# A cross-attention, encoder and decoder chain on one core: another order of the set-up's loads, separate tiles for norms and residuals, and a ring of four weight matrices

### What is the reference?

```python
def _L0_xattn_ref(query, key_value, Wq, bq, Wk, bk, Wv, bv, Wo, bo, ln_gamma, ln_beta):
    ...
    attn = jax.nn.softmax(scores, axis=-1)
    ctx = jnp.einsum('bhqk,bhkd->bhqd', attn, V)
    ctx = ctx.transpose(0, 2, 1, 3).reshape(b, lq, HID)
    out = ctx @ Wo + bo
    x = query + out
    mu = jnp.mean(x, axis=-1, keepdims=True)
    var = jnp.mean(jnp.square(x - mu), axis=-1, keepdims=True)
    return (x - mu) / jnp.sqrt(var + EPS) * ln_gamma + ln_beta
...
def _rel_bias(emb, qlen, klen):
    q = jnp.arange(qlen)[:, None]
    k = jnp.arange(klen)[None, :]
    rp = k - q
    bucket = jnp.where(rp < 0, jnp.minimum(-rp, MD - 1), jnp.minimum(rp, MD - 1) + MD)
    return emb[bucket].transpose(2, 0, 1)
...
x = src
x = x + _mha(_ln(x, enc_n1_s, enc_n1_b), _ln(x, enc_n1_s, enc_n1_b), enc_in_w, enc_in_b, enc_out_w, enc_out_b, eb)
h = _ln(x, enc_n2_s, enc_n2_b)
x = x + (jax.nn.relu(h @ enc_ff1_w.T + enc_ff1_b) @ enc_ff2_w.T + enc_ff2_b)
memory = x
...
y = tgt
yn = _ln(y, dec_n1_s, dec_n1_b)
y = y + _mha(yn, yn, dec_sa_in_w, dec_sa_in_b, dec_sa_out_w, dec_sa_out_b, sb)
y = y + _mha(_ln(y, dec_n2_s, dec_n2_b), memory, dec_ca_in_w, dec_ca_in_b, dec_ca_out_w, dec_ca_out_b, cb)
h = _ln(y, dec_n3_s, dec_n3_b)
y = y + (jax.nn.relu(h @ dec_ff1_w.T + dec_ff1_b) @ dec_ff2_w.T + dec_ff2_b)
return y
```

### Which lines change?

Set-up: `XT`, `CT`, `C` and `X` of the first sequence are loaded right behind the relative-bias inputs; the 128 x 256 output matrices used for the biases go to the hidden tile instead of the ring, so ring loads wait for no set-up product; the bias products use four score banks instead of two; ACT stores the lines, and its two feed-forward loads are issued behind them; the three groups of tables are issued one at a time, ahead of the 5th, 7th and 9th matrix. Passes: the ring has four slots instead of eight, with another order in SyncE's list; XE, XN and Y become two tiles each, and the encoder's output gets its own tile CF, so that waits for the one before refer to other steps.

```diff
 SP_ORDER = """
-    ldC/1 w.k.SA/1 ldX/1 w.o.ENC/1 w.q.SA/1 w.q.XA/0 w.v.SA/1 w.k.XA/0 w.o.CA/2 store/3 ldXT/0 ldCT/0 w.v.XA/0
-    w.k.CA/1 w.o.SA/1 w.k.ENC/0 w.q.ENC/0 w.o.XA/0 w.q.CA/1 w.v.ENC/0 w.v.CA/1
+    ldC/1 w.o.XA/1 ldX/1 w.q.CA/2 w.v.ENC/1 w.v.CA/2 w.o.ENC/1 w.k.SA/1 w.q.SA/1 store/3 ldXT/0 ldCT/0 w.q.XA/0
+    w.k.XA/0 w.v.SA/1 w.o.CA/2 w.v.XA/0 w.k.CA/1 w.o.SA/1 w.k.ENC/0 w.q.ENC/0
 """
 
 
 SP, SP_LAG = parse(SP_ORDER)
 MAX_LAG = max(lag for lags in (PE_LAG, ACT_LAG, DVE_LAG, POOL_LAG, SP_LAG) for lag in lags.values())
 
-N_GP, N_PAIR, N_SLOT, N_RING = 4, 2, 4, 8
+N_GP, N_PAIR, N_SLOT, N_RING = 4, 2, 4, 4
 
 
 
 exclusive((F1A, F2A), (F1B, F2B))
 for l in ("E1", "E2", "L0", "D1", "D2", "D3"):
     ordered(DVE, DVE_LAG, ("nx", l), ("ln", l), 1)
-ordered(POOL, POOL_LAG, ("add", "dec_ff2"), ("add", "sa_bo"), 1)
+ordered(POOL, POOL_LAG, ("add", "dec_ff2"), ("add", "ca_bo"), 1)
+ordered(POOL, POOL_LAG, ("add", "ca_bo"), ("add", "sa_bo"), 1)
 
...
-        XE = sb("XE", [P, 1, D])
-
-        Y = sb("Y", [P, TQ, D])
+        CF = sb("CF", [P, 1, D])
+        XE = {l: sb("XE_" + l, [P, 1, D]) for l in ("E1", "E2")}
+
+        Y = {a: sb("Y_" + PRE[a], [P, TQ, D]) for a in (SA, CA)}
         YF = sb("YF", [P, TQ, D])
         YT = {a: sb("YT_" + PRE[a], [P, KC, LQ]) for a in (SA, CA)}
         YTF = sb("YTF", [P, KC, LQ])
 
-        XN = sb("XN", [P, TQ, D])
+        XN = {l: sb("XN_" + l, [P, TQ, D]) for l in ("D1", "D2")}
...
+
         def bv_cols(a, c):
-
-            return XN[:].rearrange("p c n -> p (c n)")[:, P * c:P * (c + 1)] if a % 2 == 0 else (
-                YT[SA][:].rearrange("p c n -> p (c n)")[:, P * c:P * (c + 1)])
+            spread = (XN["D1"] if a < 2 else YT[SA])[:].rearrange("p c n -> p (c n)")
+            at = D * (a % 2) + P * c
+            return spread[:, at:at + P]
+
+        def bo_bank(a):
+            return PS_SC[:, a // 2, a % 2, 0:D]
 
 
         @block.sync
             for r in range(3):
                 sp.dma_start(rel_sb[:, r, 0, :], rel_up[r]).then_inc(toep, 16)
                 sp.dma_start(rel_sb[:, r, 1, :], rel_down[r]).then_inc(toep, 16)
-            sp.wait_ge(built, 6)
-            for r in range(3):
-                sp.dma_start(lines[r], line[r][0:H]).then_inc(lines_out, 16)
-                sp.dma_start(lines_back[r], line_back[r][H:2 * H]).then_inc(lines_out, 16)
-
-            def tables():
+            early = [("ldXT",), ("ldCT",), ("ldC",), ("ldX",)]
+            nb0 = bass.ds(0, 1)
+            for (kind,), to, of_ in zip(early, (XT, CT, C, X), (x_t, ctxt_t, ctxt, x)):
+                done = loaded[kind]["sem"][SP_LAG[kind,]]
+                if kind == "ldC":
+                    sp.dma_start(C[0:LK, :, :], ctxt[nb0].rearrange("b k d -> k b d")).then_inc(done, 16)
+                elif kind == "ldX":
+                    sp.dma_start(X[:], x[nb0].rearrange("b (t p) d -> p (b t) d", p=P)).then_inc(done, 16)
+                else:
+                    sp.dma_start(to[:], of_[nb0].rearrange("b (c p) k -> p (b c) k", p=P)).then_inc(done, 16)
+
+            def tables(a):
+                r, w = REL.index(a), bias_width(a)
                 sp.wait_ge(lines_out, 96)
-                for r, a in enumerate(REL):
-                    w = bias_width(a)
-                    for g in range(4):
-                        for row, n, to in ((0, P - 32 * g, 32 * g), (P - 32 * g, 32 * g, 0)):
-                            if n:
-                                at = r * H * LINE + 4 * g * LINE + (0 if a == SA else P - LK) + row
-                                sp.dma_start(tq[a][to:to + n, g, :, :],
-                                             bass.AP(lines_back.tensor, at, [[1, n], [LINE, 4], [1, w]])).then_inc(
-                                                 tq_in[a], 16)
-                    w = queries(a)
-                    sp.dma_start(tk[a][:], bass.AP(lines.tensor, r * H * LINE + LQ - w, [[1, P], [LINE, H], [1, w]])).then_inc(
-                        tk_in[a], 16)
+                for g in range(4):
+                    for row, n, to in ((0, P - 32 * g, 32 * g), (P - 32 * g, 32 * g, 0)):
+                        if n:
+                            at = r * H * LINE + 4 * g * LINE + (0 if a == SA else P - LK) + row
+                            sp.dma_start(tq[a][to:to + n, g, :, :],
+                                         bass.AP(lines_back.tensor, at, [[1, n], [LINE, 4], [1, w]])).then_inc(tq_in[a], 16)
+                w = queries(a)
+                sp.dma_start(tk[a][:], bass.AP(lines.tensor, r * H * LINE + LQ - w, [[1, P], [LINE, H], [1, w]])).then_inc(
+                    tk_in[a], 16)
+
+            ahead_of = {4: ENC, 6: SA, 8: CA}
+            n_matrix = [0]
 
             def body(it):
                 for s, seq in steps(SP, SP_LAG, it):
                     nb = bass.ds(seq[0] + seq[1], 1)
                     if kind == "w":
                         slot = matrix_slot(*s[1:])
-                        free = matrix_free(s, it)
-                        if free is None and slot < 4:
-                            sp.wait_ge(bo_full, slot + 1)
-                        wait(sp, free)
+                        if n_matrix[0] in ahead_of:
+                            tables(ahead_of[n_matrix[0]])
+                        n_matrix[0] += 1
+                        wait(sp, matrix_free(s, it))
                         settle(sp)
                         sp.dma_start(w_ring[:, slot].rearrange("p c n -> p (c n)"), wm[:, 4 * s[2] + "qkvo".index(s[1])]).then_inc(
                             matrix_in[slot]["sem"][SP_LAG[s]], 16)
+                        continue
+                    if s in early and first(seq):
                         continue
                     done = loaded[kind]["sem"][SP_LAG[s]]
                     if kind == "ldCT":
                         settle(sp)
                         sp.dma_start(CT[:], ctxt_t[nb].rearrange("b (c p) k -> p (b c) k", p=P)).then_inc(done, 16)
                     elif kind == "ldC":
-                        wait(sp, (full, ("mem",), before(seq)))
+                        wait(sp, (xn_ready, ("E2", 0), before(seq)), (pre_added, ("add", "enc_ff2"), before(seq)))
                         settle(sp)
                         sp.dma_start(C[0:LK, :, :], ctxt[nb].rearrange("b k d -> k b d")).then_inc(done, 16)
                     elif kind == "ldXT":
                         settle(sp)
                         sp.dma_start(out[nb].rearrange("b (t p) d -> p (b t) d", p=P), YF[:]).then_inc(done, 16)
 
-            body(0)
-            tables()
-            passes(sp, body, NB - MAX_LAG, 1)
+            passes(sp, body, NB - MAX_LAG)
             wait(sp, (loaded["store"], ("store",), (NB - 1, 0)))
 
...
             mm, tr = nc.tensor.matmul, nc.tensor.transpose
+            pe.wait_ge(wo_loaded, 80)
+            for a in range(4):
+                pe.wait_ge(bv_spread, a + 1)
+                for c in range(KC):
+                    i = mm(bo_bank(a), bv_cols(a, c), wo[:, a, c, :], start=c == 0, stop=c == KC - 1)
+                i.then_inc(bo_full, 1)
             pe.wait_ge(ident_made, 4)
             pe.wait_ge(zeroed, N_ZEROED)
-            pe.wait_ge(w_loaded, 96)
-
-            for a in range(4):
-                pe.wait_ge(bv_spread, a + 1)
-                if a >= 2:
-                    pe.wait_ge(bo_added, a - 1)
-                for c in range(KC):
-                    i = mm(PS_GP[:, a % 2, 0:D], bv_cols(a, c), w_ring[:, a, c, :], start=c == 0, stop=c == KC - 1)
-                i.then_inc(bo_full, 1)
-            pe.wait_ge(bo_added, 4)
 
...
         def _(act):
             copy = nc.scalar.copy
+            act.dma_start(col_sb[:], cols).then_inc(cols_loaded, 16)
             for a in range(4):
-                act.dma_start(w_ring[:, a].rearrange("p c n -> p (c n)"), wm[:, 4 * a + 3]).then_inc(w_loaded, 16)
-            act.dma_start(col_sb[:], cols).then_inc(w_loaded, 16)
+                act.dma_start(wo[:, a].rearrange("p c n -> p (c n)"), wm[:, 4 * a + 3]).then_inc(wo_loaded, 16)
             act.dma_start(row_sb[:].rearrange("p r d -> p (r d)"),
-                          bass.AP(rows.tensor, 0, [[0, P], [1, len(ROWS) * D]])).then_inc(w_loaded, 16)
+                          bass.AP(rows.tensor, 0, [[0, P], [1, len(ROWS) * D]])).then_inc(wo_loaded, 16)
+            act.wait_ge(built, 6)
+            for r in range(3):
+                act.dma_start(lines[r], line[r][0:H]).then_inc(lines_out, 16)
+                act.dma_start(lines_back[r], line_back[r][H:2 * H]).then_inc(lines_out, 16)
             act.dma_start(ff1_sb[:].rearrange("p m c n -> p m (c n)"), wff1).then_inc(ff_loaded, 16)
             act.dma_start(ff2_sb[:].rearrange("p m c n -> p m (c n)"), wff2).then_inc(ff_loaded, 16)
-            act.wait_ge(w_loaded, 96)
+            act.wait_ge(cols_loaded, 16)
             act.wait_ge(bk_made, 8)
 
...
+            dve.wait_ge(cols_loaded, 16)
+            for a in range(4):
```

(67 more changed lines are left out.)

### Where does the old version spend its time?

The page is one execution under the profiler, slowest core; times in us unless marked ns, Lnnn a source line. Parts: engine busy times, 40 slices in busy tenths (PEclk is TensorE's granted clock), DMA queues, the critical chain, the costliest instruction groups (busy, mean ns, idle before and its releaser), DMA issues.

```text
span 4723.8 us, 134850 instructions
## 1 busy us (share of the span) xinstructions
PE 4569.0 (97%) x51280; PEld 3333.3 (71%) x51280; DVE 3744.4 (79%) x6266; ACT 2539.6 (54%) x5057; POOL 915.9 (19%) x1287
## 2 busy tenths in 40 slices
PE   4899999999999999999999999999999999999997
PEld 3677777777777777777777777777777777777775
DVE  4788888788888888888887888888888888888884
ACT  2455555555555555555555555555555555555553
POOL 0111211212122121112112121121211121121120
PEclk8999999999999999999999999999999999999998
DMA  5222222222222222222222222222222222222220
GB/s 182 70 70 77 67 75 79 68 73 79 68 73 76 68 74 75 68 79 68 73 79 68 73 81 68 71 79 65 75 77 66 78 72 69 79 68 75 79 64 19
DMA packets 240079, 349.60 MB, mean 74 GB/s; under 512 B 44800, under 2 KB 108064, under 8 KB 239648
## 3 DMA queue, kind: packets, MB, share of 16 engines
q1 hardware_dynamic: 238880, 342.62, 25.6%
q10 hardware_dynamic: 1152, 6.32, 0.3%
HBM read 331.97 MB, written 16.89 MB: 74 GB/s over the span
## 4 chain that ended last, share of the span: by engine, by line
PE 86%; DVE 7%; issue 5%; SPq 1%; DMA 0%; POOL 0%; DVEq 0%; ACT 0%; ACTq 0%; POOLq 0%
PE GP L615 23%; PE GP L607 15%; PE GP L723 10%; PE GP L748 9%; PE SC L678 9%; PE GP L736 7%; PE SC L652 4%; PE SC L672 4%; PE SC L641 3%; PE GP L600 3%; DVE NM_xa L940 2%; DVE PR L951 1%; DVE OB L969 1%; DVE OB L974 1%; PE GP L711 1%
## 5 line engine op out<-in xcount | busy, mean ns | idle before, releaser
L793 ACT ACTIVATE PR<-PR 128x1024 f32<-128x1024 f32 (+2 forms) x768 | 792.2, 1048 | 318.0 <-DVE PR L958 184.8
L615 PE MATMUL GP<-ff_sb,HID 128*128 128x256 f32 (+1 forms) x3072 | 714.3, 386 | 1.7 <-ACT HID L832 1.7
L615 PEld LDWEIGHTS GP<-ff_sb,HID 128*128 128x128 f32 (+1 forms) x3072 | 561.5, 188 | 105.4 <-issue 12.5
L940 DVE TENSOR_REDUCE NM_sa<-SC 128x4 bf16<-128x1024 f32 (+1 forms) x384 | 449.7, 1211 | 56.7 <-PE SC L652 53.7
L748 PE MATMUL GP<-YTF,ff_sb 128*128 128x256 f32 x2048 | 482.0, 384 | 1.1 <-ACT YTF L776 1.1
L832 ACT ACTIVATE HID<-GP,col_sb 128x256 f32<-128x256 f32 (+1 forms) x1024 | 351.2, 424 | 148.6 <-PE GP L748 148.6
L748 PEld LDWEIGHTS GP<-YTF,ff_sb 128*128 128x128 f32 x2048 | 380.0, 191 | 69.9 <-ACT HID L832 20.6
L951 DVE TENSOR_TENSOR PR<-SC,tk_ca 120x1024 f32<-120x1024 f32 x256 | 301.6, 1220 | 116.4 <-PE SC L678 113.6
L951 DVE TENSOR_TENSOR PR<-SC,tk_sa 128x1024 f32<-128x1024 f32 x256 | 301.6, 1220 | 112.0 <-PE SC L678 112.0
L940 DVE TENSOR_REDUCE NM_xa<-SC 128x8 bf16<-128x960 f32 x256 | 284.5, 1153 | 78.0 <-PE SC L652 78.0
L969 DVE STREAM_TRANSPOSE OB<-GP 128x512 f32<-128x512 f32 x448 | 316.7, 707 | 16.8 <-PE GP L723 16.7
(11 more groups left out here) (184 smaller groups left out, 9143.0 us busy)
## 6 DMA issues: line engine op xcount, KB each, us to landing
w_ring<-in_wm SPq DMA_DIRECT2D x1024, 256.0 KB, 2.7
XT<-in_x_t SPq DMA_DIRECT2D x64, 256.0 KB, 2.9
X<-in_x SPq DMA_DIRECT2D x64, 256.0 KB, 2.7
out<-YF SPq DMA_DIRECT2D x64, 256.0 KB, 2.2
CT<-in_ctxt_t SPq DMA_DIRECT2D x64, 120.0 KB, 2.5
C<-in_ctxt SPq DMA_DIRECT2D x64, 120.0 KB, 2.1
ff_sb<-in_wff ACTq DMA_DIRECT2D x2, 2048.0 KB, 13.1
tk_sa<-lines SPq DMA_DIRECT2D x1, 2048.0 KB, 10.5
```

The lines of the kernel that those rows point to most:

```text
L615: i = mm(b_[0:nt, D * t:D * (t + 1)], src[:, k, nt * t:nt * (t + 1)], w[:, k, :], start=k == 0, stop=k == n_k - 1)
L793: nc.scalar.activation(dst, src, ACT.Exp).then_inc(p_ready["sem"][ACT_LAG[s]], 1)
L940: nc.vector.tensor_reduce(dst[:, :, 2 * cs[0]:2 * cs[0] + w], pair(s)[0:nt, :, 0:w * n].rearrange("p j (m n) -> p j m n", n=n), AX.X, ALU. ...
```

### How long did it take before?

| what | before |
|---|---|
| median of 3 runs | 4726.55 us (4722.05 to 4727.39) |
| the profiled execution | 4725.71 us, span 4723.8 us, granted clock 0.99 |
| PE matmul busy | 4569.0 us (97%) |
| DVE busy | 3744.4 us (79%) |
| ACT busy | 2539.6 us (54%) |
| POOL busy | 915.9 us (19%) |
| DMA | 349.60 MB, mean 74 GB/s |
| chain that ended last | PE 86%, DVE 7%, issue 5%, SPq 1% |
| one ring matrix, issue to landing | 256.0 KB, median 2.7 us |
| `ff_sb` (2 loads) | 2048.0 KB each, 13.1 us to landing |
| `tk_sa` | 2048.0 KB, 10.5 us to landing |

### Faster or slower?

About level: a run takes 0.21% less time than it did.

The change made the kernel 0.21% faster, under half of what was forecast. The median of 19 runs is 4714.7 us (4710.72 to 4717.41), against 4724.43 us (4719.94 to 4727.55) for 19 runs of the kernel before; the ratio is 0.9979, with a 95% interval from 0.9972 to 0.9986. That is 9.7 us where 22 were forecast. The profiled executions have spans of 4713.0 and 4723.8 us, 10.9 us apart before rounding.

A forecast was written before the change was run, and what follows sets the result against it. The prediction took TensorE to set the passes (matmuls busy 987.65 of 1000 us), leaving idle time to win at the start: 23.5 - 1.5 = 22 us, 4726.5 - 22 = 4704.5 us, between 4692 and 4717.

The forecast's parts named there:

- The wait for C: At the start, TensorE's wait for the first encoder transposes goes because C is loaded among the first transfers: 23.5 us gained.
- the charge against it: At the start, tables, feed-forward matrices and the encoder's value matrix share the queues with running work: 1.5 us lost.
- Nothing for the sooner first projection: At the start, projection 2 to 3 us sooner, but XA's value matrix must wait for its slot, then land: 0 counted.
- Zero for the passes: In the passes, ring of four just long enough, new tiles lift only other engines' waits: 0 us.
- The way to the other side: In the passes, SyncE's in-order list makes one matrix 0.5 us late: 30 us over 60 passes, 4734 us; no separate chance.

### Why the forecast of 22 us came out as 10

**The main cause.** The gain at the start is real and about as large as forecast, but the change also put one new wait and one moved wait into sequencers at places where TensorE has no slack, and 61 passes paid for them. In the trace the changed kernel is 21.5 us ahead at its first store, and 8.1 us of that are gone by the 62nd store, at 133 ns in each pass of 71.8 us. Another 2.5 us go while the pipeline drains, of which 0.9 us are shown to be the change's. That leaves 10.9 us, the difference of the spans of 4723.8 and 4713.0 us; the medians are 9.7 us apart.

**The wait for C: right, with luck in the charge against it.** The forecast counted 23.5 us for TensorE's wait for the first encoder transposes, because SyncE issued the load of C at 47.16 us behind all tables, and charged 1.5 us for transfers that now share the queues with work: 22 us. The wait went, and the transposes came 22.06 us sooner (38.45 against 60.51 us). But the 1.4 us missing to 23.5 are made up otherwise than by a charge of 1.5: the first projection started 4.2 us sooner, and TensorE then stood 6.99 us for one matrix. That these two, with the steps behind them, come to a number so near the charge is luck. In the kernel before with only the loads of C and X moved ahead of the lines, the first store came 22.85 us sooner, the passes took as long as before, and the time fell from 4726.11 to 4705.83 us.

**Nothing for the sooner first projection, because of the ring of four: the mechanism came as said, and the size was missed.** The forecast said that XA's value matrix has to wait for a slot, so that starting the first projection 2 to 3 us sooner gives nothing. The projection started 4.2 us sooner and ended at 19.31 us, SyncE held the value matrix until then, with its queue standing in order behind it, and issued it at 19.40. It landed at 27.05 us, 7.6 us later instead of the usual 2.6, with a DMA share of 0.99 between 20.0 and 27.2 us; so the value product came at 27.18 us, later than in the kernel before (24.33). With eight slots in the changed kernel, and the order of loads of before, it came at 20.17 us, and the first store came 9.1 us sooner. That start is 30.6 us ahead of the kernel before instead of 21.5, though 3.7 of the 9.1 us come behind the first encoder transposes and may be the granted clock's (0.95 there against 0.90).

**Zero for the passes: this step failed.** The forecast argued that a ring of four is long enough, since one matrix gets its slot 7.1 us ahead of its use and lands in 2.7 us, and that second tiles only lift waits of engines that do not set the pace. Both arguments look at when data is there. The trace agrees on that: the encoder's value matrix was issued 7 us ahead of its product. But a wait that is already fulfilled still takes its place in a sequencer, and the change lengthened the step there in two places where nothing hides it:

- The second XN tile gives the D2 normalisation (the layer norm ahead of the decoder's cross-attention) a second wait, for transposes that ended long ago. The wait for POOL's power, which is the one that ends last, moves to a register instruction ahead of it, and the normalisation starts 90 ns later behind the end of the power (126 against 36 ns, medians over the passes). TensorE waits right behind it. With one XN tile put back the idle time ahead of it fell from 1.30 to 1.21 us, and 61 passes took 5.45 us less.
- The ring of four, with its list of loads, leaves the number of waits ahead of the encoder's value product as it was, but puts one waiting instruction between that product and the single small one ahead of it. TensorE loses 95 ns (0.19 against 0.10 us from one to the other). With a ring of eight and the list of before it was 0.10 us again, and 61 passes took 3.6 us less.

With both put back, the passes took 4378.49 us, against 4379.79 in the kernel before and 4387.89 in the changed one: nothing else in the change slows the loop. Why the ring of four compiles to waits in that place (how many matrices share a semaphore, two a pass on this one now and one before, or SyncE's other list) was not separated; only the two together were tried.

**The way to the other side: the right stretch, the wrong mechanism.** The forecast named a matrix that comes late by 0.5 us in each pass and costs 30 us. The trace shows no wait of TensorE for a matrix between 400 and 4550 us; the loss had the form that this rival had, a small sum in every pass, at about a quarter of its size, and more than half of it came from the second XN tile and not from the ring.

**The end: not in the forecast.** Of the 2.5 us, 0.9 us is a collision. The CA residual now has a Y tile of its own, so POOL's add need not wait for VectorE's normalisation, which reads the same input. In the last sequence POOL starts it 69 ns ahead of the normalisation. This is the timeline after:

```profile
4649.07 1.26 POOL L1069 TENSOR_TENSOR Y_ca<-Y_sa,row_sb 128x512 f32<-128x512 f32 x1
4649.14 1.66 DVE L942 TENSOR_SCALAR XN_D<-Y_sa,mvD,rstdD 128x256 f32<-128x256 f32 x2 [1.20 <-POOL rstdD L1030]
4650.86 0.69 PE L611 MATMUL GP<-ident,XN_D 128*128 128x128 f32 x2 [4.84 <-DVE XN_D L942]
```

and before:

```profile
4660.88 0.74 DVE L924 TENSOR_SCALAR XN<-Y,mvD,rstdD 128x256 f32<-128x256 f32 x2 [1.20 <-POOL rstdD L1013]
4661.67 0.69 PE L600 MATMUL GP<-ident,XN 128*128 128x128 f32 x2 [3.91 <-DVE XN L924]
```

The pair of normalisations takes 1.66 instead of 0.74 us, and TensorE waits 4.84 instead of 3.91 us. The same happened in the three other runs of the changed kernel with one or both costs taken out (1339 to 1342 ns for the first of the pair), and not in the kernel before with the two loads moved. The other 1.6 us come from TensorE's clock, and nothing ties them to the change: behind a wait of 2.58 us that both kernels have, the granted clock fell to the lower of its two levels, 1.2 GHz, for 3.4 us in the changed kernel and stayed at 2.4 GHz in the one before; in that time the value product of SA took 3.14 instead of 1.99 us, and the product of CA's probabilities ahead of it 1.55 instead of 1.06 us. What decides between the two was not tried. The kernel before with only the two loads moved, which has none of the new tiles and the ring of eight, had such a stretch too (granted clock 0.52 from 4598 to 4605 us), and from its 62nd store to the end of its span it took 116.7 us, as long as the changed kernel (116.4); the kernel before took 113.9.

### What carries over to other kernels?

Where one engine is busy 98.8% of a loop, count a new or moved wait as an instruction in a sequencer and not only as a delay of data: here one more wait on the chain that this engine waits for cost 90 ns in every pass, and one waiting instruction moved behind a single short product 95 ns, though all data was there. In 61 passes the two ate 8.1 of 21.5 us. Second buffers exchange one wait for another, so look on which chain the new one stands before adding them. Try the small part of a rewrite alone: moving two loads gave 20.3 us, and the large rewrite that contains that move 9.7.

### What did the runs show of the hardware that was not expected?

- A GpSimd add can hold a VectorE normalisation up for all of its rest. One normalisation (128x256, float32, in SBUF) took 1341 ns when a GpSimd add that reads SBUF had started 69 ns ahead of it, and ended 149 ns behind the add; in the loop the same instruction has a median of 410 ns. The same pair in the runs with a ring of eight or one XN tile gave 1342 and 1340 ns. The Trainium skill, SBUF — State Buffer, section Who interferes with whom, says that VectorE in one of its 2-port modes, which `tensor_scalar` can enter, contends with GpSimd for a shared pair of ports: whoever issues first keeps it for the whole instruction and the other "fully blocks". By that rule the trace agrees: 1192 ns of the 1341 are the rest of the add. Not every VectorE instruction is held up: in the kernel before, the transposes that write `YT_sa` took 446 ns beside a wide add and 445 ns without.
- The same collision stands in the passes, unseen in the time. The encoder's normalisations take 405 ns alone (count: min/median/max ns; before, then after):

```profile
L924 DVE TENSOR_SCALAR XE<-C,mvE,rstdE x128: 372/405/1490, 59.1 to 4621.9; 120x256 f32<-120x256 f32 x128
...
L942 DVE TENSOR_SCALAR XE_E<-C,mvE,rstdE x128: 373/796/1497, 36.8 to 4608.5; 120x256 f32<-120x256 f32 x128
```

Before, 56 of the 128 took about 1.2 to 1.5 us, each beside a wide GpSimd add; in the changed kernel 63 did and 64 more took about 0.8 us, so that VectorE is busy 24 us longer in all (3768.3 against 3744.4 us). TensorE's steps around the transposes that read them differ by under 2 ns a pass, so this cost nothing here.

- The two steps of the loop repeat almost to the nanosecond. The step to the encoder's value product was 98 to 100 ns in every pass of the loop before and 193 to 195 ns in every one after. The intervals between the stores agree to 0.9 us in two kernels with the same passes, so the causes of 3.6 and 5.45 us stand clear of that, though each was measured in one trace.
